# Layer 2 adds its output onto the node table with an accumulating scatter, and the sorted rows lose their destination input

**Profile.** How to read it: one execution, slowest core, us unless ns; L and a number is a source line. 1 busy time by engine, 2 the same in 40 slices (tenths; PEclk the granted TensorE clock), 3 DMA queues, 4 the chain that set the end, 5 groups by cost and what they waited for, 6 DMA issues and landing times. The chain is left out here.

```text
span 3294.1 us, 58612 instructions
## 1 busy us (share of the span) xinstructions
PE 2652.3 (81%) x18015; PEld 2311.5 (70%) x18015; DVE 2581.3 (78%) x7197; ACT 1579.9 (48%) x3357; POOL 1553.7 (47%) x1490
## 2 busy tenths in 40 slices
PE   6887863657800007999999979999999999999999
PEld 2666642553400007999999979999999999999998
DVE  8766758887987675666666668888888888888887
ACT  1666642554412223444444445555555555555554
POOL 3666647506777344233333134444444444444443
PEclk7999995898955558999999989999999999999999
DMA  4888863657724432222222123333333333333332
GB/s 102 251 254 247 250 186 102 181 181 112 90 71 140 150 114 79 79 78 78 78 83 83 55 91 92 92 94 94 94 94 92 92 92 91 92 93 94 93 93 66
DMA packets 306332, 378.05 MB, mean 115 GB/s; under 512 B 101846, under 2 KB 243386, under 8 KB 304646
## 3 DMA queue, kind: packets, MB, share of 16 engines
q1 hardware_dynamic: 232406, 250.82, 25.4%
q0 software_dynamic: 73808, 125.88, 15.3%
HBM read 314.89 MB, written 194.32 MB: 155 GB/s over the span
## 5 line engine op out<-in xcount | busy, mean ns | idle before, releaser
L1790 POOL DMA_INDIRECT u_gb<-GS,u_idx x391 | 392.7, 1004 | 776.7 <-ACT u_gb L1880 710.0
L1948 PE MATMUL u_O_ps<-low,u_uT_hi 128*128 128x256 f32 x3128 | 428.7, 279 | 0.0
L1927 PE MATMUL u_U_ps<-low,u_hT_hi 128*128 128x512 f32 x1564 | 428.4, 395 | 0.0
L1511 POOL DMA_INDIRECT m_xin<-Xfull,m_idx x196 | 199.7, 1019 | 421.8 <-ACT m_xn L1632 358.4
L1948 PEld LDWEIGHTS u_O_ps<-low,u_uT_hi 128*128 128x128 f32 x3128 | 393.2, 188 | 0.0
L1900 ACT ACTIVATE u_xn<-u_xt,u_nmr,u_rstd 128x256 f32<-128x256 f32 x391 | 214.1, 595 | 333.2 <-DVE u_nmr L1830 330.9
L1927 PEld LDWEIGHTS u_U_ps<-low,u_hT_hi 128*128 128x128 f32 x1564 | 294.2, 188 | 71.9
L1848 DVE SCALAR_TENSOR_TENSOR u_uT_lo<-u_uT_ps,u_uT_hi 128x512 fp32r<-128x512 f32 x391 | 252.0, 686 | 88.6 <-ACT u_uT_hi L1906 85.0
L1906 ACT ACTIVATE u_uT_hi<-u_uT_ps 128x512 fp32r<-128x512 f32 x391 | 212.2, 595 | 154.4 <-PE u_uT_ps L1938 148.7
L1880 ACT ACTIVATE u_gb<-ub1r 128x512 f32<-128x512 f32 x391 | 225.5, 624 | 95.2 <-DVE u_ua L1860 84.9
L1927 PE MATMUL u_U_ps<-low,u_hT_lo 128*128 128x512 f32 x782 | 263.8, 418 | 2.5 <-DVE u_hT_lo L1842 2.5
(11 more groups left out here) (371 smaller groups left out, 6983.8 us busy)
## 6 DMA issues: line engine op xcount, KB each, us to landing
u_xt<-Xfull SPq DMA_DIRECT2D x195, 256.0 KB
out_dram<-u_ot SPq DMA_DIRECT2D x195, 256.0 KB, 2.8
Xfull<-in_x SPq DMA_DIRECT2D x78, 510.0 KB
GS<-m_gs SPq DMA_DIRECT2D x49, 512.0 KB, 4.3
F<-b_high SPq DMA_DIRECT2D x49, 260.0 KB, 3.7
b_fring<-by_dst SPq DMA_DIRECT2D x49, 256.0 KB, 3.3
H<-b_h SPq DMA_DIRECT2D x49, 256.0 KB, 2.0
b_fring<-H SPq DMA_DIRECT2D x49, 256.0 KB, 2.7
```

Of the source, the lines that this page charges most:

```text
L1511: pool.indirect_dma_start(out=xin[:, s, j, q, :], out_offset=None, in_=Xfull, in_offset=bass.IndirectOffsetOnAxis(ap=idx[:, s, j, q:q + 1] ...
L1790: pool.indirect_dma_start(out=gb[:, s, j, :], out_offset=None, in_=GS, in_offset=bass.IndirectOffsetOnAxis(ap=idx[:, s, j:j + 1], axis=0), ...
L1927: mm = pe.matmul(U_ps[j][:, :], hT[h_part][:, k, j * P:(j + 1) * P], uw1[w_part][:, k, :], start=((w_part, h_part) == PARTS[0] and k == 0) ...
L1948: mm = pe.matmul(O_ps[:, j * D:(j + 1) * D], uT[u_part][:, j, m, :], uw2[w_part][:, m, :], start=((w_part, u_part) == PARTS[0] and m == 0) ...
```

**Starting point.**

- median of 3 runs: 3285.69 us
- profiled execution, its own time: 3295.87 us
- its span: 3294.1 us
- TensorE matmul busy: 2652.3 us (81%)
- VectorE busy: 2581.3 us (78%)
- ScalarE busy: 1579.9 us (48%)
- GpSimd busy: 1553.7 us (47%)
- transfers: 378.05 MB, mean 115 GB/s

**Task.**

```python
def gat_conv(h, src, dst, W, al, ar, residual):
    feat = (h @ W).reshape(N, H, D)
    el, er = jnp.sum(feat * al, axis=-1), jnp.sum(feat * ar, axis=-1)
    e = jax.nn.leaky_relu(el[src] + er[dst], NEG_SLOPE)
    ex = jnp.exp(e - jax.ops.segment_max(e, dst, num_segments=N)[dst])
    a = ex / jax.ops.segment_sum(ex, dst, num_segments=N)[dst]
    rst = jax.ops.segment_sum(feat[src] * a[:, :, None], dst, num_segments=N)
    if residual:
        rst = rst + h.reshape(N, H, D)
    return jax.nn.elu(rst).reshape(N, H * D)

h = jnp.maximum(_layernorm(x), 0.0)
h = gat_conv(h, src, dst, W1, al1, ar1, residual=False)
x = x + gat_conv(h, src, dst, W2, al2, ar2, residual=True)
h = jnp.maximum(_layernorm(x), 0.0)
# messages from [h[src], h[dst], attr] through mW1, mW2, summed over src; update from [h, sums] through uW1, uW2
x = x + (h + updated)
```

**Patch.** The destination rows of x are gathered into the ring xs beside the source rows, and by_dst no longer carries them. Layer 2 no longer loads x and adds it: its scatter adds onto the copy of x in Xfull. The captured sums (cap) are no longer kept: both layers store their running sums to new tables R1 and R2, and one gather per layer fetches the 128 sums that the fix needs. In layer 2 the odd tile of each pair is weighed on ScalarE by four activations. A slot of row is now waited for by VectorE ahead of its keys, and not by the gather.

```diff
-    by_dst = dram("by_dst", [EDGES, EROW], F32)
+    by_dst = dram("by_dst", [EDGES, XROW], F32)
+    R1 = dram("R1", [EDGES, D], F32)
+    R2 = dram("R2", [EDGES, D], F32)
...
                         if t >= XRING:
                             pool.wait_ge(normed, t - XRING + 1)
-                        if t >= RING:
-                            pool.wait_ge(row_out[t % RING], 16 * (t // RING))
...
                         pool.indirect_dma_start(
-                            out=row[:, t % RING, XROW:EROW], out_offset=None, in_=x,
-                            in_offset=bass.IndirectOffsetOnAxis(ap=idx[:, 0, t:t + 1], axis=0)).then_inc(xd_in[t % RING], 16)
+                            out=xs[:, t % XRING, 1, :], out_offset=None, in_=x,
+                            in_offset=bass.IndirectOffsetOnAxis(ap=idx[:, 0, t:t + 1], axis=0)).then_inc(xd_in[t % XRING], 16)
...
                     def put(t):
                         first_slot = t % RING
+                        if t >= RING:
+                            for s in range(first_slot, first_slot + 2):
+                                dve.wait_ge(row_out[s], 16 * (t // RING))
...
+                    def store_r(G_):
+                        sp.wait_ge(acc_made, G_ + 1)
+                        sp.dma_start(r_rows[:, 2 * G_:2 * G_ + 2, :], acc[:, G_ % 3, :, :]).then_inc(r_out[G_ % 3], 16)
+
+                    def store_q(G_):
+                        sp.wait_ge(acc2_made, G_ + 1)
+                        sp.dma_start(q_rows[:, 2 * G_:2 * G_ + 2, :], acc[:, G_ % 3, :, :]).then_inc(q_out[G_ % 3], 16)
...
-                    staged(PAIRS, (store_f2, 12), (store_h, 6), (load_f, 0))
+                    staged(PAIRS, (store_f2, 12), (store_h, 6), (store_r, 4), (load_f, 0))
...
-                        sp.dma_start(pair(xring, G_), sorted_rows[:, 2 * G_:2 * G_ + 2, XROW:EROW]).then_inc(x_in[G_ % FR], 16)
...
+                    def fetch_sums(table, out_of, k):
+                        if k == 0:
+                            pool.wait_ge(rgot_zero, 1)
+                        for s in range(3):
+                            pool.wait_ge(out_of[s], 16 * len(range(s, PAIRS, 3)))
+                        pool.sem_inc(apart, 1)
+                        pool.indirect_dma_start(out=rgot[:, k, :], out_offset=None, in_=table,
+                                                in_offset=bass.IndirectOffsetOnAxis(ap=edge_i[:, 0:1], axis=0),
+                                                bounds_check=EDGES - 1, oob_is_err=False).then_inc(rgot_in, 16)
+
+                    fetch_sums(R1, r_out, 0)
...
                                                     in_=h1[:, G_ % FR, j, :], in_offset=None,
-                                                    bounds_check=N_NODES - 1, oob_is_err=False).then_inc(x_out[G_ % FR], 16)
+                                                    bounds_check=N_NODES - 1, oob_is_err=False,
+                                                    compute_op=ALU.add).then_inc(x_out[G_ % FR], 16)
...
+                    fetch_sums(R2, q_out, 1)
                     pool.wait_ge(xf_made, 1)
...
-                    def weigh(G_, source, gate, made):
+                    def weigh(G_, source, gate, made, tiles=2):
                         gate()
-                        for j in range(2):
+                        for j in range(tiles):
...
-                    def add_even(G_):
+                    def add_even(G_, out_of):
                         t, a = 2 * G_, G_ % 3
+                        if G_ >= 3:
+                            dve.wait_ge(out_of[a], 16 * (G_ // 3))
                         dve.scalar_tensor_tensor(acc[:, a, 0, :], acc[:, (G_ - 1) % 3, 1, :], cont[:, t:t + 1], val[:, G_ % 2, 0, :],
                                                  ALU.mult, ALU.add)
-                        dve.scalar_tensor_tensor(cap[:, :], val[:, G_ % 2, 0, :], headf[:, t:t + 1], cap[:, :], ALU.mult, ALU.add)
 
                     def add_odd(G_, made):
                         t, a = 2 * G_ + 1, G_ % 3
-                        dve.scalar_tensor_tensor(cap[:, :], val[:, G_ % 2, 1, :], headf[:, t:t + 1], cap[:, :], ALU.mult, ALU.add)
+                        if made is acc2_made:
+                            dve.wait_ge(odd_made, G_ + 1)
...
-                    dve.tensor_tensor(rfix[:, :], C_ps[:, 0:D], cap[:, :], ALU.add).then_inc(rfix_made, 1)
+                    dve.wait_ge(rgot_in, 16)
+                    dve.tensor_tensor(rfix[:, :], C_ps[:, 0:D], rgot[:, 0, :], ALU.add).then_inc(rfix_made, 1)
...
-                    def add_x(G_):
-                        dve.wait_ge(x_in[G_ % FR], 16 * (G_ // FR + 1))
-                        dve.tensor_tensor(pair(h1, G_), pair(h1, G_), pair(xring, G_), ALU.add).then_inc(x1_made, 1)
...
+                    def weigh_odd(G_):
+                        if G_ == 0:
+                            act.wait_ge(a_ready, 1)
+                        else:
+                            act.wait_ge(acc2_made, G_ - 1)
+                        t = 2 * G_ + 1
+                        for h in range(HEADS):
+                            last = act.activation(val[:, G_ % 2, 1, h * D_HEAD:(h + 1) * D_HEAD], feat(t)[:, h * D_HEAD:(h + 1) * D_HEAD],
+                                                  ACT.Copy, scale=a4[:, h, t:t + 1])
+                        last.then_inc(odd_made, 1)
+
...
+                    weigh_odd(0)
                     for T in range(PAIRS):
+                        if T + 1 < PAIRS:
+                            weigh_odd(T + 1)
                         exp_r2(T)
```

More of the change, by code:

```diff
@@ L42 @@
 XROW = D + HEADS + 2
-EROW = XROW + D
 FROW = D + HEADS
@@ L186, in build @@
             prod = onehots[:, AV_AT + 4 * D:AV_AT + 6 * D].rearrange("p (k d) -> p k d", k=KD)
-            row = t_("row", [P, RING, EROW])
-            xs = t_("xs", [P, XRING, D])
+            row = t_("row", [P, RING, XROW])
+            xs = t_("xs", [P, XRING, 2, D])
             xn = t_("xn", [P, 2, 2, D])
@@ L227, in build @@
             xs_in = [sm(f"xs_in{s}") for s in range(XRING)]
-            xd_in = [sm(f"xd_in{s}") for s in range(RING)]
+            xd_in = [sm(f"xd_in{s}") for s in range(XRING)]
             row_out = [sm(f"row_out{s}") for s in range(RING)]
@@ L295, in gather @@
                             pool.wait_ge(normed, t - XRING + 1)
-                        if t >= RING:
-                            pool.wait_ge(row_out[t % RING], 16 * (t // RING))
                         pool.sem_inc(apart, 1)
                         pool.indirect_dma_start(
-                            out=xs[:, t % XRING, :], out_offset=None, in_=x,
+                            out=xs[:, t % XRING, 0, :], out_offset=None, in_=x,
                             in_offset=bass.IndirectOffsetOnAxis(ap=idx[:, 1, t:t + 1], axis=0)).then_inc(xs_in[t % XRING], 16)
                         pool.indirect_dma_start(
-                            out=row[:, t % RING, XROW:EROW], out_offset=None, in_=x,
-                            in_offset=bass.IndirectOffsetOnAxis(ap=idx[:, 0, t:t + 1], axis=0)).then_inc(xd_in[t % RING], 16)
+                            out=xs[:, t % XRING, 1, :], out_offset=None, in_=x,
+                            in_offset=bass.IndirectOffsetOnAxis(ap=idx[:, 0, t:t + 1], axis=0)).then_inc(xd_in[t % XRING], 16)
                     def scatter(t):
@@ L340, in stats @@
                         dve.wait_ge(xs_in[t % XRING], 16 * (t // XRING + 1))
-                        dve.bn_stats(st[:, t % 2, 0, :], xs[:, t % XRING, :])
-                        dve.wait_ge(xd_in[t % RING], 16 * (t // RING + 1))
-                        dve.bn_stats(st[:, t % 2, 1, :], row[:, t % RING, XROW:EROW])
+                        dve.bn_stats(st[:, t % 2, 0, :], xs[:, t % XRING, 0, :])
+                        dve.wait_ge(xd_in[t % XRING], 16 * (t // XRING + 1))
+                        dve.bn_stats(st[:, t % 2, 1, :], xs[:, t % XRING, 1, :])
                     def join_stats(t):
@@ L483, in apply @@
                         s, a = t % 2, t % 4
-                        act.activation(xn[:, s, 0, :], xs[:, t % XRING, :], ACT.Identity, scale=rstd[:, a, 0:1], bias=nmr[:, a, 0:1])
-                        act.activation(xn[:, s, 1, :], row[:, t % RING, XROW:EROW], ACT.Identity,
+                        act.activation(xn[:, s, 0, :], xs[:, t % XRING, 0, :], ACT.Identity, scale=rstd[:, a, 0:1], bias=nmr[:, a, 0:1])
+                        act.activation(xn[:, s, 1, :], xs[:, t % XRING, 1, :], ACT.Identity,
                                        scale=rstd[:, a, 1:2], bias=nmr[:, a, 1:2]).then_inc(normed, 1)
@@ L495, in evac_f @@
                         act.wait_ge(f_summed, t + 1)
+                        if t >= RING:
+                            act.wait_ge(row_out[t % RING], 16 * (t // RING))
                         act.activation(row[:, t % RING, 0:FROW], F_ps[:, 0:FROW], ACT.Copy).then_inc(f_made, 1)
@@ L679, in build @@
             edge_i = t_("edge_i", [P, 2], I32)
```

(62 more changed lines are left out.)

**After the run.** Faster: a run takes 1.5% less time than it did.

The kernel takes 3236.85 us, the median of four runs (3235.17 to 3236.98), against 3284.75 us before (3282.08 to 3298.09): ratio 0.9845, 95% interval 0.9818 to 0.9872, so 1.5% faster. The prediction was 3223 us, with a range of 3190 to 3262 us.

A forecast was written before the change was run, and what follows sets the result against it. GpSimd was taken to bound layer 2's first twenty pairs, VectorE its last part. Savings of 30 us in layer 2, 23 us in layer 1 and 10 us in the first stage sum to 63 us: 3223 us, range 3190 to 3262.

The forecast's parts named there:

- 30 us in layer 2: Layer 2: work taken from VectorE saves 19 us and about 18 us, less about 7 us for a fetch at the end.
- 23 us in layer 1: Layer 1: two captures leave VectorE, a 256 KB store is added; 0.5 us for each of 49 pairs, 23 us saved.
- 10 us in the first stage: First stage: sorted rows at half the width take 12.8 MB out of busy transfers, saving 10 us.
- GpSimd's work stays the same: Layer 2, first twenty pairs: GpSimd issues the same, about 5.5 us a pair, so nothing is gained there.
- the way to the other side: Layer 2: accumulating scatter holds GpSimd 3 us, not 1.13; kernel ends at about 3363 us. Chance of slower: 0.06.
- the first twenty pairs: Start of layer 2: bounded by GpSimd at about 5.5 us a pair; they gain nothing.
- the twelve pairs that split weights: Layer 2, after the first twenty pairs: from 7.0 to about 5.4 us a pair, 19 us saved.
- the sixteen others: Last part of layer 2, bounded by VectorE: from 4.4 to some 3.2 us a pair, about 18 us saved.
- The fetch of the sums at the end: End of layer 2: the fetch of a sum stands in series and costs about 7 us.
- The fewer bytes: First stage: half-width sorted rows take 12.8 MB out of transfers busy 0.82 at 249 GB/s; counted as 10 us.
- the store that was added: Layer 1: a 256 KB store raises the transfers' share of 0.64; of 0.8 us a pair, 0.5 us is counted.

**Why the prediction was right, and where it was wrong.**

The direction and the range held: 3236.85 us measured, 3223 us predicted, 3190 to 3262 us given. The sum of 63 us (30 us in layer 2, 23 us in layer 1, 10 us in the first stage) came out as 48 us, or 59 us between the two profiled executions. Its terms did not hold: the one counted as the smallest, the first stage, was the largest, and the one counted as the largest, layer 2, was zero. Two misses of opposite sign cancelled, and that the range held is in part luck.

The main cause of the 1.5% is in the first stage and in layer 1. The first stage became 33 us shorter in the trace: its sorted rows are half as wide (with narrow rows alone, in the kernel before, the stage ended 15.9 us earlier), and the gather no longer waits for a slot of the row ring (with that wait put back, the changed kernel took 3252.56 us in place of 3236.85 us). Layer 1 became 20.6 us shorter through the two capture additions that VectorE no longer makes (put back, the kernel took 3258.96 us), and 27 us between the two traces. Layer 2 gave nothing, since the accumulating scatters took back what VectorE had saved.

**The gain of layer 2: 30 us predicted, none found.** The step that failed is the assumption that GpSimd's work stays the same because it issues the same instructions. Their number did stay the same in the loop, but the accumulating scatter holds GpSimd for 1.69 us on average and the plain one for 1.13 us; at their shortest, 1.55 against 0.98 us. Over 98 tiles the difference of the means is 55 us. The prediction named an accumulating scatter that holds GpSimd for 3 us as the way to the other side, which is 1.87 us more than the plain one. A third of that, 0.56 us, was enough to take the whole gain of layer 2. With plain scatters in the changed kernel (the addition of x left out) it took 3190.53 us, 46 us less. With the accumulating form alone, in the kernel before, the time grew by only 24 us, because there VectorE, at 4.4 us and more a pair, still hid it in the later pairs.

Between the starts of the scatters, the first twenty pairs went from 5.7 to 6.7 us each, 20 us more in all, where nothing was to change. The next twelve went from 5.6 to 4.2 us (18 us less) and the sixteen after them from 4.5 to 4.05 us (8 us less); with 1 us more in the last pair this leaves the 4.6 us that the loop became shorter. VectorE's own steps came out close to the prediction or better: 5.3 us in the twelve pairs that split weights, where 5.4 us was said, and 2.7 us in the sixteen others where nothing held it back, for 3.2 us. But two accumulating scatters take GpSimd at least 3.7 us, so the sixteen others could not fall that far. The fetch of the sums at the end was put at 7 us, and the stretch behind the loop became 6.3 us longer.

The Trainium skill says, in "DMA: Bandwidth & Descriptors", section "SWDGE vs HWDGE vs iDMA", that for transfers issued from GpSimd a program on that engine computes the descriptors, and that accumulating is tied to that path. The trace agrees in what one can see of it: GpSimd is busy for 1.55 us against 0.98 us per issue, and the queue's packets rose from 5964 to 15280 for the same 11.65 MB. That the added time on GpSimd goes into these packets is not shown by any run here.

**The first stage: 10 us predicted, 33 us in the trace.** The size of this term was wrong, and one part of it was missing. The fewer bytes were priced at 10 us and are worth 16 us. The wait that moves from the gather to VectorE was not priced at all, and is worth 15 to 16 us. GpSimd scatters one tile and then gathers another; before the change that gather waited for the scatter that GpSimd had issued one tile, or four issues, earlier. Without a wait four issues take about 5.1 us, and a scatter landed after 5.1 us in the median and 6.3 us at most, so that many of the gathers had to wait. In the profile this wait has no name: the idle time before the gather is put down to "issue", 42.7 us over 65 gathers, where 0.30 us each would make 20 us. The diff shows the wait, and the time to landing beside the interval between issues gives its size. Without it GpSimd issues 40 transfers in every 50 us, one each 1.25 us, and has become the limit of this stage.

**Layer 1: 23 us predicted, 21 to 27 us found.** The size held, but the reason given for it did not. The two capture additions are 39 us of VectorE's work; the prediction took VectorE as the limit and 16 us off for the store that was added. The first part is right: where TensorE's granted clock is 1.00, a pair takes 3.90 us in the kernel before and VectorE waits for nothing that the profile shows. The second is not: with store and captures together a pair also takes 3.90 us. What eats the saving is the exchange between VectorE, TensorE and ScalarE, which takes over at 3.65 us a pair. Of 0.8 us a pair only 0.25 us are saved at full clock, 12 us over 48 pairs.

The rest came from a term that the prediction does not have, TensorE's clock. Where it was granted at 0.73 to 0.80, a pair of the kernel before took 4.5 us on average in place of 3.90 us. In the changed kernel the clock stands at 1.00 from 40 us after the first weighing on; in the kernel before it was still between 0.64 and 0.80 up to 116 us after it, and reached 1.00 after 141 us. The four kernels with captures took 227 to 213 us for this layer, at mean clocks of 0.85 to 0.97; without captures it took 198 to 200 us in all four, at 0.96 to 0.98. So that 23 us came out near the measured size is luck in part. Why the clock rises so much later with the captures is open, as no run changed it alone. That this also makes the kernel before scatter by 16 us and the changed one by 2 us fits, but was not tested.

The sum has two small slips, neither of which matters: 0.5 us for 49 pairs is 24.5 us and not 23 us, and 1.2 us for sixteen pairs is 19 us and not 18 us.

**What to carry to other kernels.**

Before moving work off an engine, count what the next engine has to do per step, with its gaps, and price every instruction whose form changes, even if their number stays the same: here VectorE had 77 us less to do in layer 2's loop and waited 71 us more for GpSimd's scatters. An accumulating scatter replaces a load and an addition. With the form alone the last pairs kept their 4.4 us, so it can be estimated to pay where the engine that issues it has slack of more than 0.6 us per issue; in a loop that this engine bounds, the form costs its 0.56 us a tile, and the addition that it saves is on an engine that waits anyway. Where several engines exchange results in each step, taking work off the busiest one gains only until the exchange itself is the limit: here 0.25 us of 0.8 us. And look for waits on a transfer that was issued only one step earlier: "issue" gaps above the usual 0.30 us are their trace, and moving such a wait to a later reader was worth as much as halving the bytes.

**What was not expected of the hardware.**

- An accumulating indirect scatter of 128 rows of 1 KB held GpSimd for 1.55 us at its shortest, the plain one for 0.98 us, in every kernel that had it. It took 4.7 us to land in place of 3.1 us (medians of the changed kernel and of the same with plain scatters). For the same bytes its queue counted 15280 packets in place of 5968, with 37.2% of the transfer engines' time in that stretch in place of 15.9%. At the end of layer 2 the transfers' share rose to 0.94 at 208 GB/s, where stage a moved 242 GB/s at 0.80.
- Layer 1 with the same work of VectorE ran at mean granted clocks of TensorE between 0.85 and 0.97 in four kernels, and was up to 14 us longer at the lower one. Its two levels are 1.2 and 2.4 GHz, so a mean between 0.50 and 1.00 is a mixture of them. In the kernel before the clock stood at 0.73 while TensorE was busy 15.5 of 25 us, and at 1.00 later, while it was busy 14.0 of 25 us with more matmuls; in layer 2, where it has no work, it was granted 0.50. The Trainium skill, in "TensorE: Matmul & The Clock Gate", section "Part 1: The HAM clock gate", ties the level to how busy TensorE has been; the 0.50 of layer 2 agrees, and what kept the level low in the first part of layer 1 is not shown here.
